# Second attention's value products after the next tile's first exponent head, a third exponent bank, and input preparation inside the first shared pass

## The edit

1. In an iteration that has second attention, the value products of one tile (V2) stood ahead of all four heads' exponent products of the next tile; they now stand behind the first head's and the first attention's value products. The ring of exponentials grows from 11 to 14 slots. To make room, `rope` has no tile of its own and lies in the ring.
2. The exponent products take the least recently used of several banks: 2, 3 and 4 in first attention of batch 0, 2, 3 and 5 in the last second attention, 2 and 3 elsewhere, as before.
3. `TOK_TAIL` of batch 1 stood behind the preparation of batch 0's second attention (`HEADS`); it now stands inside the first `A12`, at positions 6 to 32.

```diff
--- before.py
+++ after.py
@@ -56,7 +56,7 @@
 BIAS_PAD = 96
 BIAS_W = NT * P
 BIAS_LEN = BIAS_W + P - 1
-PT_RING = 11
+PT_RING = 14
 CUT = 5
 PARTS = (range(0, CUT), range(CUT, NT))
 CHUNK_TILES = 3
@@ -195,7 +195,7 @@
         t2 = step("T2", i1) if i1 is not None and heads(i1) == NH else []
         v2, v1, e1 = parts("V2", i2, a2_k), parts("V1", j2, a1_k), parts("E1", j1, a1_k)
         if i1 is not None:
-            rest = (v2 + t2 + step("X2", i2) + step("T1", j1) + spread(e2[0] + e2[1] + e2[2], v1)
+            rest = (t2 + step("T1", j1) + spread(e2[0], v1) + v2 + e2[1] + step("X2", i2) + e2[2]
                     + step("O1", j2) + step("O2", i2) + spread(e2[3], e1))
         else:
             rest = v1 + step("T1", j1) + step("O1", j2) + v2 + step("X2", i2) + step("O2", i2) + e1
@@ -212,6 +212,7 @@
 X_AT = [0, 2, 4, 4, 5, 11, 12, 14, 17, 18, 20, 22, 24, 27, 30, 33]
 NEXT_AT = [19, 21, 25, 28, 30, 32, 32, 35, 39, 43]
 WEIGHTS_AT = [0, 2, 3, 4, 4, 5, 6, 8, 9, 10]
+TAIL_AT = [6, 12, 16, 20, 26, 32]
 START_AT = [5, 7, 8, 10, 12, 13, 15, 16, 16, 16, 16, 16, 16]
 A12_END = A12[:LAST_A2] + place(A12[LAST_A2:], (Y_MID, MID_AT))
 A12_TOK = A12[:LAST_A2] + place(A12[LAST_A2:], (Y_MID, MID_AT), (TOK_X, TOK_AT))
@@ -227,9 +228,10 @@
 
 
 ORDER = of_pass(-2, [[("fold", 0)]] + TOK_X + place(TOK_HEAD + TOK_TAIL, (WEIGHTS, WEIGHTS_AT)))
-ORDER += of_pass(-1, A1 + place(X_END + HEADS, (TOK_X + TOK_HEAD + TOK_TAIL, START_AT)))
+ORDER += of_pass(-1, A1 + place(X_END + HEADS, (TOK_X + TOK_HEAD, START_AT[:len(TOK_X + TOK_HEAD)])))
 for _b in range(B - 2):
-    ORDER += of_pass(_b, A12_TOK + place(MOE + MOE_END, (X_END + HEADS, X_AT), (TOK_HEAD + TOK_TAIL, NEXT_AT)))
+    ORDER += place(of_pass(_b, A12_TOK), (of_pass(-1, TOK_TAIL), TAIL_AT)) if _b == 0 else of_pass(_b, A12_TOK)
+    ORDER += of_pass(_b, place(MOE + MOE_END, (X_END + HEADS, X_AT), (TOK_HEAD + TOK_TAIL, NEXT_AT)))
 ORDER += of_pass(B - 2, A12_END + place(MOE + MOE_END, (X_END + HEADS, X_AT)))
 ORDER += of_pass(B - 1, A2 + Y_MID + MOE + MOE_END)
 
@@ -247,7 +249,8 @@
         self.scores, self.exps = {}, {}
         self.after_up, self.after_down = {}, {}
         ns = nk = nv = nu = nd = 0
-        up_in, down_in = [0] * 6, [0] * 6
+        up_in, down_in, exp_in = [0] * 6, [0] * 6, [0] * 6
+        self.exp_bank, self.exp_over = {}, {}
         for at, s in enumerate(order):
             kind, b, i = s[0], s[1], s[2]
             self.first.setdefault((kind, b), at)
@@ -259,7 +262,10 @@
                 ns += 1
             if kind in ("E1", "E2"):
                 self.exp[s] = nk
-                self.after_up[s], up_in[2 + nk % 2] = up_in[2 + nk % 2], 0
+                k = min(exp_banks(kind, b), key=lambda k: exp_in[k])
+                self.exp_bank[nk], self.exp_over[s], exp_in[k] = k, exp_in[k], nk + 1
+                self.after_up[s], up_in[k] = up_in[k], 0
+                self.after_down[s], down_in[k] = down_in[k], 0
                 assert nk < PT_RING or nk - PT_RING in self.used, "the ring of exponentials is too short"
                 nk += 1
             if kind in ("V1", "V2"):
@@ -286,6 +292,12 @@
         return sum(k in among and at <= self.first[step] for (k, _), at in self.first.items())
 
 
+def exp_banks(kind, b):
+
+
+    return (2, 3, 4) if kind == "E1" and b == 0 else (2, 3, 5) if kind == "E2" and b == B - 1 else (2, 3)
+
+
 CENTER, NORM_X, GAIN_X, SPLIT_X, SPLIT_Y = ("ln1a", "ln2a", "ln3a"), ("ln1b", "ln2b", "ln3b"), ("ln1c", "ln3c"), ("ln1c", "aosplit1"), ("ystart", "aosplit2", "rmsb")
 
 
@@ -349,7 +361,6 @@
         ht_m = sb("ht_m", [P, TOK], BF16)
         qkv_y = sb("qkv_y", [P, NT, P])
         ao_y, hn_y = qkv_y[:, :, 0:C], qkv_y[:, :, C:2 * C]
-        rope = sb("rope", [P, 2, NT, 96])
         fqb = sb("fqb", [P, NT, 4, FS], BF16)
         fkb = sb("fkb", [P, NT, 2, FS], BF16)
         fq, fqm = sb("fq", [P, 2, TOK], BF16), sb("fqm", [P, 2, TOK], BF16)
@@ -381,6 +392,7 @@
         nat = hidf[:, C * C:C * C + NWT * P].rearrange("p (k c) -> p k c", k=NWT)
         dft = hidf[0:2 * NFREQ, C * C + NWT * P:C * C + NWT * P + PATCH]
         ptf = pt[:, :, :].rearrange("p a b -> p (a b)")
+        rope = ptf[:, 0:2 * NT * 96].rearrange("p (r t c) -> p r t c", r=2, t=NT)
         c2 = ptf[0:C, 0:ROWS]
         c2b = ptf[0:C, ROWS:ROWS + NBLK * P].rearrange("p (k c) -> p k c", k=NBLK)
         used = ROWS + NBLK * P
@@ -621,12 +633,16 @@
 
                 def exp_bank(*s):
 
-                    g = plan.exp[s]
-                    if g >= 2:
-                        pe.wait_ge(s_exp, g - 1)
+                    k = plan.exp_bank[plan.exp[s]]
+                    if plan.exp_over[s]:
+                        pe.wait_ge(s_exp, plan.exp_over[s])
                     if plan.after_up[s]:
                         pe.wait_ge(s_u, plan.after_up[s])
-                    return bank[2 + g % 2]
+                    if plan.after_down[s]:
+                        pe.wait_ge(s_res, plan.after_down[s])
+                    if k == 5:
+                        pe.wait_ge(s_ao1, NT * B)
+                    return bank[k]
 
 
                 def S1(b, i, n):
@@ -980,7 +996,7 @@
                         act.wait_ge(s_used, plan.used[g - PT_RING])
                     act.wait_ge(s_st, g + 1)
                     kw, m = tokens(keys[-1]), len(keys)
-                    nc.scalar.activation(pt[0:kw, g % PT_RING, 0:m * w], bank[2 + g % 2][0:kw, 0:m * w], ACT.Exp,
+                    nc.scalar.activation(pt[0:kw, g % PT_RING, 0:m * w], bank[plan.exp_bank[g]][0:kw, 0:m * w], ACT.Exp,
                                          scale=scale_).then_inc(s_exp, 1)
 
                 def T1(b, i):
```

## The computation

```python
h = _L0_tok_ref(x, W)                       # rfft of 16-long patches, real and imaginary parts @ W.T
h = concatenate([h, txt], axis=1)
# first attention, one head of 64 channels, with a relative bias
z = _layernorm(h); a = ln(z) * g1 + b1
q, k, v = split(a @ qkv_w + qkv_b, 3)
att = softmax(q @ k.T + bias_table[rel_idx]) * scale
h = h + ln((att @ v) @ proj_w + proj_b) * g2 + b2
# second attention: 4 query heads and 2 key/value heads of 16 channels, rotary, causal
z = _layernorm(h); f = rmsnorm(z) * w1n
y = softmax(causal(rope(q) @ rope(k).T / 4)) @ v
x = z + y @ wo.T
# mixture of experts: 8 experts of hidden size 170, the 2 best per token
flat = rmsnorm(x) * w2n
out = sum_e weights[:, e] * ((silu(flat @ w1[e].T) * (flat @ w3[e].T)) @ w2[e].T)
h = h + x + out
```

## The kernel as it stood

| | |
|---|---|
| median of 3 runs | 859.53 us (859.25 to 860.37) |
| profiled execution | 861.56 us, span 859.8 us |
| TensorE matmul / weight load busy | 683.2 us (79%) / 506.7 us (59%) |
| VectorE / ScalarE / GpSimd busy | 505.3 (59%) / 341.6 (40%) / 136.2 us (16%) |
| granted TensorE clock, mean | 0.886 |
| chain that ended last | TensorE 53%, VectorE 21%, ScalarE 14%, issue 6% |

### Its profile

The page is one execution under the profiler, slowest core; times in us unless marked ns, Lnnn a source line. Parts: engine busy times, 40 slices in busy tenths (PEclk is TensorE's granted clock), DMA queues, the critical chain, the costliest instruction groups (busy, mean ns, idle before and its releaser), DMA issues.

```text
span 859.8 us, 17503 instructions
## 1 busy us (share of the span) xinstructions
PE 683.2 (79%) x6973; PEld 506.7 (59%) x6989; DVE 505.3 (59%) x1225; ACT 341.6 (40%) x773; POOL 136.2 (16%) x243
## 2 busy tenths in 40 slices
PE   6648986468899969877999878877998797875697
PEld 6326863245677647745776557645787476553376
DVE  0453425555635499765544588765544898653666
ACT  0223222445533335545543435445543442553431
POOL 5130014300102033000102132000112130001000
PEclk9956986569999889989999879989998999897799
DMA  9720003200000500000000000000000000000000
GB/s 186 145 37 1 2 1 61 39 2 2 2 2 2 100 2 1 11 5 2 2 2 1 2 0 1 11 5 2 2 2 2 1 1 13 2 2 1 1 1 13
DMA packets 23849, 14.36 MB, mean 17 GB/s; under 512 B 14426, under 2 KB 23642, under 8 KB 23770
## 3 DMA queue, kind: packets, MB, share of 16 engines
q1 hardware_dynamic: 16426, 10.86, 6.8%
q10 hardware_dynamic: 7344, 2.39, 1.5%
HBM read 12.16 MB, written 1.09 MB: 15 GB/s over the span
## 4 chain that ended last, share of the span: by engine, by line
PE 53%; DVE 21%; ACT 14%; issue 6%; ACTq 4%; POOL 2%; POOLq 0%; DVEq 0%
PE bank L685 7%; ACT pt L983 7%; PE bank L826 7%; PE bank L771 5%; DVE hid L1507 4%; PE bank L752 4%; PE bank L556 3%; PE bank L667 3%; PE bank L808 3%; PE bank L711 3%; PE bank L809 2%; PE bank L673 2%; PE bank L668 2%; DVE gsum L1497 2%; ACTq L885 2%
## 5 line engine op out<-in xcount | busy, mean ns | idle before, releaser
L1337 DVE TENSOR_REDUCE pmax<-bank 128x1 f32<-128x512 f32 (+14 forms) x252 | 134.3, 541 | 108.8 <-PE bank L714 63.2
L983 ACT ACTIVATE pt<-bank 128x512 f32<-128x512 f32 (+5 forms) x308 | 138.2, 482 | 111.9 <-PE bank L673 32.7
L808 PE MATMUL bank<-ht_m,wt_hi 128*128 128x384 bf16 (+3 forms) x264 | 90.7, 350 | 31.1 <-DVE hid L1507 30.7
L826 PE MATMUL bank<-w2s,hid 128*128 128x128 f32 (+4 forms) x792 | 105.7, 279 | 0.4 <-DVE hid L1507 0.4
L826 PEld LDWEIGHTS bank<-w2s,hid 128*128 128x128 f32 (+2 forms) x792 | 101.4, 190 | 5.8 <-DVE hid L1507 0.9
L1016 ACT ACTIVATE silu<-bank 128x384 f32<-128x384 f32 (+2 forms) x132 | 59.5, 463 | 100.3 <-PE bank L809 99.2
L685 PE MATMUL bank<-v,pt 128*128 128x65 f32 (+3 forms) x648 | 88.5, 281 | 5.7 <-ACT pt L983 5.7
L809 PE MATMUL bank<-ht_m,wt_lo 128*128 128x384 bf16 (+3 forms) x264 | 89.8, 347 | 0.0
L685 PEld LDWEIGHTS bank<-v,pt 128*128 128x128 f32 (+3 forms) x648 | 78.3, 187 | 15.3 <-issue 5.2
L1507 DVE TENSOR_TENSOR hid<-bank,silu 128x384 f32<-128x384 f32 (+2 forms) x132 | 65.9, 519 | 32.9 <-ACT silu L1016 32.1
L752 PE MATMUL bank<-fqm,fk 128*128 128x128 bf16 x576 | 60.5, 219 | 20.8 <-ACT pt L983 19.6
(11 more groups left out here) (242 smaller groups left out, 1279.2 us busy)
## 6 DMA issues: line engine op xcount, KB each, us to landing
xs<-in_x SPq DMA_DIRECT2D x8, 1024.0 KB, 11.5
hid<-in_w ACTq DMA_DIRECT2D x4, 320.0 KB
out_dram<-res SPq DMA_DIRECT2D x4, 192.0 KB, 2.3
pt<-bias_ext SPq DMA_DIRECT2D x1, 576.0 KB, 7.7
pt<-in_w ACTq DMA_DIRECT2D x1, 340.0 KB, 11.8
hid<-in_tok_w SPq DMA_DIRECT2D x1, 288.0 KB
out_dram<-res SPq DMA_DIRECT2D x4, 64.0 KB, 1.7
const<-in_const ACTq DMA_DIRECT2D x1, 212.5 KB, 3.0
```

Source lines behind the costliest of these rows:

```text
L808: nc.tensor.matmul(dst, wt(wt_hi, first + c, r), ht_m[:, a:z], start=True, stop=False)
L826: last = nc.tensor.matmul(dst[0:w, C * e0:C * (e0 + ne)], hid[0:r, t % 2, c, q0:q0 + w], w2s[0:r, C * blk:C * (blk + ne)], start=(c == 0), ...
L983: nc.scalar.activation(pt[0:kw, g % PT_RING, 0:m * w], bank[2 + g % 2][0:kw, 0:m * w], ACT.Exp, scale=scale_).then_inc(s_exp, 1)
L1337: nc.vector.tensor_reduce(parts[:, n:n + 1], bank[g % 2][0:w, 0:cols[1] - cols[0]], AX.X, ALU.max).then_inc(s_red, 1)
```

## Measured

The edit cost 2.7% of the run time.

| | kernel before | changed kernel |
|---|---|---|
| median | 859.39 us (859.14 to 860.37) | 882.65 us (880.13 to 884.57) |
| ratio to the kernel before | 1 | 1.027 (1.024 to 1.030) |
| span of the profiled execution | 859.8 us | 878.3 us |
| TensorE busy / idle in that span | 683.2 / 176.6 us | 685.8 / 192.5 us |
| mean granted clock, and so time at the 1.2 GHz level | 0.886, 196 us | 0.884, 204 us |

The account below looks back on a forecast made before the run. TensorE, issuing in order and busy 79% of the span, was nearly full or waiting for ScalarE's exponentials, so its gaps mattered. 859.5 - 9.6 (preparation) - 6 (last second attention) - 4.5 (shared passes) = 839.4, about 840 us; range 829 to 851.

Parts of the forecast that it names:

- a gain of 4.5 us in the shared passes: Three passes holding both attentions: of about 8.5 us waiting for exponentials, a sixth, 1.5 us per pass, comes back.
- 6 us in the lone second attention: Last second attention, 740 to 787 us: 1.4 us off each of the four widest tiles, 5.6, called 6.
- the limit of a full tile: Last second attention: ScalarE limits a 7.9 us full tile, four exponentials 1.2 us apart, two of 0.6 us each per step.
- The strongest counter-case: Shared passes: crowded value products starve ScalarE, which holds TensorE up; 27 us lost, time 871 us; slower had chance 0.05.
- Slower by over 0.2%: Whole kernel: chance 0.05, against 0.93 for faster by over 0.2% and 0.02 for within 0.2%.
- The moved preparation: Input preparation of the next batch, moved among second attention's first tiles: 13.8 us go, 4.2 return, net 9.6 us less.
- 13.8 us removed: Input preparation, 164.8 to 178.6 us: the stretch goes, with TensorE busy 8.4 us of it at a granted 0.50.
- the 4.2 us put back: Preparation products inside the next stage: estimated at half of 8.4 us, at its granted clock of 1.00.

## Looking back

### Why the prediction was wrong

The prediction was a gain of 19.5 us, to 840 us; the kernel became slower, 882.65 us against 859.39.

**The main cause.** The step that failed is the one that moved second attention's value products behind the next tile's first exponent products and charged nothing for what they covered: the move was booked as a gain of 4.5 us in the shared passes and as part of 6 us in the lone second attention. Measured, the new order costs 31.8 us, by a wait for GpSimd that stands in no term of the prediction. The value products of second attention had a second duty that the prediction did not see. They stood between the last scores of a tile and T2, the transpose that brings that tile's row maximum into the operand of the exponent products. In that time VectorE reduced the last scores, took the maximum over parts, and GpSimd split it in two operations; in the trace of before 1.5 us of value products cover it. The change put T2 first, and as TensorE issues in order it stands still until GpSimd has ended. T2 and T1 (the same step of first attention) waited for it 27.9 and 12.5 us in the changed kernel, where the kernel before lists one wait of 1.5 us for both. With that dependency alone taken off and the order kept (a kernel that leaves out the subtraction of the maximum), the time was 835.5 us. With the value products put back it was 850.9, and with them left in their new place but three exponent steps standing behind the last score, 855.7. The kernel before with only the new order, and the longer ring that it needs, took 891.9.

**What failed in the reasoning.** It asked what the moved products wait for (the exponentials) and what they keep waiting (ScalarE), but not what happened under them on the other engines. The prediction was read off TensorE's list of waits, and a wait that is covered doesn't stand in it. The timeline of the kernel before had the rows: GpSimd's two operations at 760.76 and 761.08, below value products from 760.60 on. The Trainium skill, "Perfetto Trace Analysis", section Optimization Strategy, advises to find the gaps of the engine one optimizes, and the semaphores they wait on. That agrees with the waits after the change, with its 27.9 us at T2; before the change the gap was not there to be found.

**Less waiting for exponentials: right in kind.** The prediction gave 4.5 us for the three shared passes and about 6 us for the lone second attention with its third bank. The waits of second attention's exponent and value products for exponentials did fall, from 27.5 to 4.4 us. Without the new waits, the moved value products are worth up to 15.3 us (850.9 against 835.5), 11.2 of it in the three stretches with shared passes. In the lone second attention, the third bank with the longer ring was nearly all: the stretch from the third to the fourth expert stage went from 85.7 to 79.4 us with the value products in their old place, and only to 77.8 us with them moved and no wait at T2.

So the 6 us foreseen there were met in size by 6.3, partly by luck. The prediction called ScalarE the limit of a full tile, with two exponentials of 0.6 us one after the other in each 1.2 us. In the timeline of the kernel before, such a pair takes 0.87 us, and ScalarE then waits 0.35 us for products while TensorE waits for ScalarE:

```profile
756.93 0.39 PE L752 MATMUL bank<-fqm,fk 128*128 128x128 bf16 x4 [0.48 <-ACT pt L983]
...
757.41 0.87 ACT L983 ACTIVATE pt<-bank 128x512 f32<-128x512 f32 x2 [0.35 <-PE bank L752]
```

With two banks the two engines wait for each other in turn, and neither is the limit. With the third bank, the longer ring and the products in their old place, the waits of exponent products for exponentials in this stage fell from 5.8 to 0.3 us.

**The strongest counter-case was a wrong mechanism.** It foresaw a slower kernel, 871 us, by ScalarE starving through crowded value products. The kernel in which the products are as crowded but T2 waits for nobody took 835.5 us. Slower by over 0.2% had been given a chance of only 0.05.

**The moved preparation: right, too large.** Predicted were 13.8 us removed and 4.2 us put back, 9.6 net. With the value products in their old place, the first shared pass starts 13.0 us sooner after the lone first attention and, up to its experts, lasts 8.9 us longer: 115.0 us became 123.9, with 6.0 us more TensorE busy time and 2.9 us more idle. Net about 4 us. The step that was off is the 4.2 us put back, which measured 8.9: the products were priced at a granted clock of 1.00 and no waits. The stage they landed in begins at a granted 0.55, and from 163.6 to 190 us, with the preparation in it, was granted 0.82. And as the steps stand in line with everything else, TensorE also waited for them: 1.7 us for the copies of the turned queries and keys and 0.7 us for the projection's bank. The first scores of second attention, now straight behind the stacking of its keys, waited 1.7 us for the key copy `fk`. The same stage before has none of these three waits. ScalarE, too, does its share of the preparation in line: five casts and copies of it stand between 178.00 and 180.48 us ahead of the first full tile's exponentials, and TensorE waits 2.03 us for those, where no such wait was over 0.5 us before:

```profile
181.11 0.38 PE L768 MATMUL bank<-fqm,fk 128*128 128x128 bf16 x4 [2.03 <-ACT pt L999]
```

With the new order the same move gained more: the stretch up to the experts of batch 0 went from 179.6 us (the new order alone) to 170.5, or 9.1 us. Why the two differ is open; each is read from one execution.

**The clock.** Idle time doesn't explain all of the loss. Against the kernel with the value products put back, the changed kernel's profiled execution is 29.6 us longer: TensorE is idle 23.7 us more and busy 5.9 us more, for the same instructions. The idle time is near what the waits give: 38.9 us more at T2 and T1, 4.0 more for ScalarE's copy of T2's result, 18.9 less for exponentials, together 24.0. Its mean granted clock is 0.884 against 0.894, which makes 204 us at the 1.2 GHz level against 180 (twice the part missing to 1, times the span). The lone second attention was granted 0.99 before and 0.89 after, with T2's gaps of 1.2 to 1.5 us as what is new in it. The stage was granted 0.97 with the value products put back, 0.94 with no wait at T2 and 0.85 with the new order alone. But from 778 to 791 us of the changed kernel, with gaps of 1.21 and 1.50 us in it, it was granted 1.00. That the gaps cause the lower clock is argued from these rows, not isolated. The Trainium skill, "TensorE: Matmul & The Clock Gate", section The HAM clock gate, says that "the default state is throttled, and activity releases the throttle"; with that rule the traces agree, as the kernel with fewer gaps has 24 us less at the lower level.

**Open.** T2 and T1 were taken off their waits together; how the loss is shared between them is known only from the waits, 27.9 to 12.5 us. The merged parts (banks, ring, preparation) were not run one by one; only their sum, 9 to 10 us, is measured by runs, and its parts are read from traces of one execution each. Why the preparation seems to gain more, and the third bank less, with the new order is not shown.

### What to carry to other kernels

Before work is moved on an engine that issues in order, read the timeline of the other engines under that work: whatever runs there and is awaited by the next step loses its cover, and no list of waits shows it. Here 1.5 us of value products per tile hid a chain over VectorE and GpSimd, and losing it cost 32 us where the move itself could have brought up to 15. To keep such a move, the chain needs new cover. Ending the scores three steps sooner brought back 27 of the 32 us, but at 855.7 us the kernel was still slower than with the value products in their old place (850.9): here the move did not pay. Check also that the tensors now at the front of the list were ready early, and what moved work brings with it on the other engines.

### What the runs showed of the hardware

Two tiny GpSimd operations on 128 x 4 values (0.23 and 0.22 us), with a 0.16 us reduction ahead of them and 0.05 to 0.08 us between them, make 0.84 us from the start of the reduction at 789.53 to T2 at 790.37. With the reductions of the scores, TensorE stood still for 1.50 us there. In each of the two sets of runs the kernel before spread by 1.3 us or less (859.1 to 860.4, 859.9 to 861.2), the changed kernel by 4.4 (880.1 to 884.6), and the four variants by 4.0 to 8.7 us, also the one with the value products in their old place (850.5 to 855.8). What makes them spread is not shown.
